# Key and value projections of a cross attention, split over the four column tiles of TensorE

### What is the reference?

```python
def _L0_xattn_ref(q, k, v, Wq, bq, Wk, bk, Wv, bv, Wo, bo):   # q (2, 256, 256), k = v = ctx_512 (2, 4096, 128)
    qh = (q @ Wq + bq).reshape(B, LQ, HEADS, D_K).transpose(0, 2, 1, 3)     # 16 heads of 16
    kh = (k @ Wk + bk).reshape(B, LKV, HEADS, D_K).transpose(0, 2, 1, 3)
    vh = (v @ Wv + bv).reshape(B, LKV, HEADS, D_K).transpose(0, 2, 1, 3)
    scores = jnp.einsum('bhqd,bhkd->bhqk', qh, kh) * scale
    attn = jax.nn.softmax(scores, axis=-1)
    out = jnp.einsum('bhqk,bhkd->bhqd', attn, vh)
    return out.transpose(0, 2, 1, 3).reshape(B, LQ, D_MODEL) @ Wo + bo
...
x = x + _L0_xattn_ref(_layernorm(x), ctx_512, ctx_512, ...)
x = x + _L0_attn_ref(...)
x = x + _L0_ffn_ref(...)
```

### What does the change do?

Each matmul of 128 stationary columns in the two jobs becomes four of 32 columns. Each of the four writes its own 32 partitions of the same PSUM bank and streams the same moving operand as before. Operands, results, banks, semaphores and the order of the jobs stay.

```diff
+COLS = [slice(32 * c, 32 * c + 32) for c in range(4)]
...
                     if kind == "K":
                         b, half = divmod(i // 8, 2)
                         at = 512 * (i % 8)
-                        mm = pe.matmul(o, wk[:, P * half:P * half + P], ctxT[:, b, at:at + 512], start=True, stop=True)
+                        for col in COLS:
+                            mm = pe.matmul(o[col], wk[:, P * half + col.start:P * half + col.stop], ctxT[:, b, at:at + 512],
+                                           start=True, stop=True)
                     if kind == "V":
                         b, half = divmod(i // 8, 2)
                         for q in range(4):
                             t = 4 * (i % 8) + q
-                            mm = pe.matmul(o[:, P * q:P * q + P], ctxT[:, b, P * t:P * t + P],
-                                           wv[:, P * half:P * half + P], start=True, stop=True)
+                            for col in COLS:
+                                mm = pe.matmul(o[col, P * q:P * q + P], ctxT[:, b, P * t + col.start:P * t + col.stop],
+                                               wv[:, P * half:P * half + P], start=True, stop=True)
```

### Where does the old version spend its time?

How to read it: one execution, slowest core, us unless ns; L and a number is a source line. 1 busy time by engine, 2 the same in 40 slices (tenths; PEclk the granted TensorE clock), 3 DMA queues, 4 the chain that set the end, 5 groups by cost and what they waited for, 6 DMA issues and landing times. The chain is left out here.

```text
span 760.2 us, 14905 instructions
## 1 busy us (share of the span) xinstructions
PE 688.4 (91%) x6006; PEld 432.4 (57%) x6006; DVE 507.9 (67%) x949; ACT 450.0 (59%) x656; POOL 93.0 (12%) x164
## 2 busy tenths in 40 slices
PE   5887999999999999999999898899996679769995
PEld 3553455555555555556555455676663545459883
DVE  5688698877788868787898104748663667661223
ACT  2522587777777877777777894534554236532222
POOL 1203310012110023100006200100000100020000
PEclk9987699999999999999999999959997869967998
DMA  8788045356326633664370000050000060000000
GB/s 288 149 126 144 9 60 67 52 75 84 42 44 85 84 43 43 85 84 56 43 135 2 2 2 1 0 206 32 1 2 1 0 221 2 14 3 1 1 1 28
DMA packets 23868, 44.04 MB, mean 58 GB/s; under 512 B 8824, under 2 KB 17272, under 8 KB 20916
## 3 DMA queue, kind: packets, MB, share of 16 engines
q1 hardware_dynamic: 22840, 42.30, 31.1%
q10 hardware_dynamic: 960, 0.79, 0.4%
HBM read 17.13 MB, written 0.52 MB: 23 GB/s over the span
## 5 line engine op out<-in xcount | busy, mean ns | idle before, releaser
L660 DVE TENSOR_REDUCE mx<-ps 128x1 f32<-128x512 f32 x448 | 282.5, 685 | 58.5 <-PE ps L772 57.8
L594 ACT ACTIVATE PT<-ps 128x1024 f32<-128x1024 f32 x256 | 259.7, 1024 | 60.6 <-PE ps L790 60.0
L806 PE MATMUL ps<-PT,Vg 128*32 128x256 f32 x2048 | 160.8, 392 | 0.9 <-issue 0.7
L772 PE MATMUL ps<-stack,QSx 48*128 48x512 f32 x512 | 137.7, 509 | 5.3 <-DVE mx L666 4.0
L790 PE MATMUL ps<-QTx,stack 50*128 50x256 f32 x1024 | 113.6, 288 | 4.8 <-ACT QTx L615 2.5
L790 PEld LDWEIGHTS ps<-QTx,stack 50*128 50x128 f32 x1024 | 104.3, 189 | 21.8 <-ACT PT L594 8.3
L772 PEld LDWEIGHTS ps<-stack,QSx 48*128 48x128 f32 x512 | 55.1, 189 | 105.0 <-DVE mx L660 56.8
L806 PEld LDWEIGHTS ps<-PT,Vg 128*32 128x32 f32 x2048 | 42.3, 108 | 36.7 <-ACT PT L594 2.2
L1524 ACT ACTIVATE PT<-ps 128x1024 f32<-128x1024 f32 x32 | 32.8, 1025 | 31.8 <-PE ps L1352 31.6
L1578 DVE TENSOR_REDUCE Qg<-ps 128x2 f32<-128x512 f32 x64 | 41.1, 683 | 13.8 <-PE ps L1328 13.3
L666 DVE TENSOR_REDUCE mx<-ps 128x2 f32<-128x1024 f32 x32 | 37.4, 1218 | 4.6 <-PE ps L772 4.5
(11 more groups left out here) (284 smaller groups left out, 819.2 us busy)
## 6 DMA issues: line engine op xcount, KB each, us to landing
stack<-kpt SPq DMA_DIRECT2D x180, 128.0 KB, 4.6
ctxn<-in_ctx_dram SPq DMA_DIRECT2D x8, 512.0 KB, 11.1
ctxT<-in_L_ffn_w_dram SPq DMA_DIRECT2D x8, 512.0 KB, 7.4
big<-in_L_ffn_w_dram SPq DMA_DIRECT2D x8, 512.0 KB, 7.5
stack<-kpt SPq DMA_DIRECT2D x20, 64.0 KB, 3.0
kpt<-in_L_attn_Wqkv_w_dram SPq DMA_DIRECT2D x1, 768.0 KB, 4.9
X<-in_x_dram SPq DMA_DIRECT2D x1, 512.0 KB, 4.4
out_dram<-X SPq DMA_DIRECT2D x2, 256.0 KB, 2.1
```

The lines of the kernel that those rows point to most:

```text
L594: act.activation(PTs[s % 4], ST[s % 2], ACT.Exp, scale=SCALE).then_inc(s_probs, 1)
L660: dve.tensor_reduce(mx[:, g % 2, u % 8, u // 8:u // 8 + 1], max_bank(n), AX.X, ALU.max).then_inc(s_max_reduced, 1)
L772: pe.matmul(max_bank(n), QSx[t, g % 2, r // 2, :], stack[t, g % 2, r // 4, 512 * c:512 * c + 512], start=True, stop=True).then_inc(s_max_s ...
L806: mm = pe.matmul(ACC[32 * j:32 * j + 32, 0:L], Vg[:, g % 2, v0:v0 + 32], PTs[s % 4][:, L * j:L * j + L], start=(t == 0), stop=(t == SPG - 1))
```

### How fast was the old version?

| what | value |
|---|---|
| time, median of 3 runs | 761.75 us (758.65 to 769.56) |
| the profiled execution's own time | 761.92 us |
| span of the profiled execution | 760.2 us |
| PE busy | 688.4 us (91%), 6006 matmul instructions |
| PEld busy | 432.4 us (57%), 6006 weight loads |
| DVE busy | 507.9 us (67%) |
| ACT busy | 450.0 us (59%) |
| V projections, L831 | 256 instructions, 35.7 us busy |
| K projections, L826 | 48 instructions, 27.4 us busy |

### What happened to the run time?

Change in run time: -1.1%.

| | before | after |
|---|---|---|
| time, median | 760.93 us (8 runs, 756.31 to 769.56) | 752.98 us (8 runs, 752.16 to 754.12) |
| ratio to before | | 0.9885, 95% interval 0.9854 to 0.9916 |
| span of the profiled execution | 760.2 us | 752.1 us |
| PE matmul instructions | 6006 | 6918 |

The change makes the kernel faster by 1.1%, 8 to 9 us. The first part of the page of the kernel after has busy time, share of the span and instructions of each engine.

A forecast was written before the change was run, and what follows sets the result against it. TensorE was taken to set the pace (88.99 of 90 us busy); V jobs gain 3 us, K jobs lose nearly 1, a gain of 2 to 3 us, some lost where VectorE is waited for: 759 us, range 751 to 773.

The forecast's parts named there:

- the one for V: V projection jobs: each goes from 1.09 to about 0.99 us, 0.10 less; 3 us gained over 32 jobs.
- the one for K: K projection jobs: each goes from 0.96 to about 0.99 us, 0.03 more; nearly 1 us lost over 24 jobs.
- the four column tiles run side by side: Changed projection jobs: four column tiles run side by side as in self attention, eight instructions of 256 columns taking 0.43 us.
- The strongest way to the other side: V jobs: issue and weight loads hold short instructions; each job takes 1.36 us, 0.27 more, the kernel about 770 us.
- the step from a job in column tiles to the line behind it: End of each changed V or K job: TensorE's step to the next form of instruction costs 0.13 us.
- all 32 V jobs count: V projection jobs: 0.10 us less in each of the 32 counts nearly in full, 3 us together.

### Why was the prediction right in its direction and range, and too small in its size?

The prediction said 759 us, a gain of 2 to 3 us, in a range of 751 to 773 us. The kernel took 752.98 us, 8 to 9 us less than before: direction and range held, and the gain was about three times the one forecast. Two terms were missing, the step in front of the jobs and the granted clock. That the terms for the jobs themselves came to a size near the measured one is partly luck: the one for V was too large and the one for K had the wrong sign.

**The main cause.** TensorE sets the pace of the attention (busy for 88.99 of 90 us from 260 to 350 us, before and after), and running the jobs as four matmuls of 32 stationary columns takes 4.3 us from it in the 20 pairs of projection jobs: from the first group's output copy to the last group's it is 326.4 us before and 322.1 after, and 322.0 with the column tiles in the pairs alone. The rest lies outside this stretch. The 16 early jobs give about 1.3 us: with column tiles in them alone the first copy starts at 128.8 us and not at 130.1, at the same granted clock of 0.70 from 48 to 94 us (one trace of each). A granted clock that is at half level less goes with another 2.1 us (1.1 to 3.1). Together that is 7.7 us of the 8 to 9.

**That the four column tiles run side by side, and that short instructions are not held by issue or weight loads: right.** A V pair takes 1.86 us for 64 instructions of 128 columns. Streaming alone, by the 0.43 us that eight instructions of 256 columns took in the self attention, is 4 x 0.43 = 1.72 us, and 0.14 us is left, most of it the step to the next line. The strongest way to the other side, 1.36 us for each V job, did not come about: at full clock a single job took 1.01 us against 1.09. The Trainium skill's page "TensorE: Matmul & The Clock Gate", Part 3 on packing small matmuls, says that weight loads overlap with running matmuls only when the row group differs or the weights go to the background buffer. Here all four tiles use the same 128 rows, and the 64 loads of a pair still leave no time of their own beside the 0.14 us; whether they go to the background buffer no run shows.

**The step into full-width weights: the term that was missing.** The prediction counted the step from a job in column tiles to the line behind it (0.13 us), but not the one before it. The sums of the line ahead are in column tiles already. Before the change they took 0.57 us up to the job's start, and afterwards 0.46, for 0.43 us of streaming by the same measure. Twenty times 0.11 us is 2.2 us, half of what the pairs gave. Another 0.10 us lay behind the first full-width instruction of a pair: in a K pair the second started 0.53 us after the first and the next ones 0.43 us apart, while in column tiles they start 0.43 us apart throughout. That these are steps between forms, and not in the main a saving per matmul, is shown by the kernel that had column tiles only in the second job of each pair: the 0.57 us stayed, a V pair took 2.10 us instead of 1.98 and a K pair 2.06 instead of 1.91, and the attention grew by 2.4 us, although half of the matmuls had been changed. What the engine does in the step no run shows. The section on LDWEIGHTS of the Trainium skill's page "TensorE: Matmul & The Clock Gate" gives columns / 1.2 in ns, an estimate of 107 ns for 128 columns, which is near the 0.11 us of the step. The loads themselves last longer in the traces, 186 to 192 ns for 128 columns and 106 to 110 for 32 (the shortest and the median), but the difference, about 80 ns for 96 columns, agrees with it:

```profile
L831 PEld LDWEIGHTS ps<-wv,ctxT x256: 186/192/334, 31.6 to 401.6; 128*128 128x128 f32 x128
L836 PEld LDWEIGHTS ps<-wv,ctxT x1024: 106/110/178, 32.1 to 395.0; 128*32 128x32 f32 x171
```

**The size of a job: two errors.** The prediction took 1.09 us for a V job before the change, from one that runs alone, and charged every new job 0.13 us for the step to the line behind. But 24 of the 32 V jobs and 16 of the 24 K jobs run in pairs: two V jobs took 1.98 us, 0.99 each, already before, and the step out is paid once for two. So a V job in a pair gained 0.06 us (a pair 1.98 to 1.86) where 0.10 had been forecast, and a K job gained 0.04 (a pair 1.91 to 1.83) where a loss of 0.03 had been. A V job by itself took 1.01 us, near the forecast 0.99. (That 0.99 is 4 x 0.215 + 0.13; with the 0.21 that is written there it would be 0.97.)

**That all 32 V jobs count: right but for a few.** Eight of them run alone before 60 us, and each took 0.08 us less at full clock. From the start of the first (31.62 us before) to that of the sixth it is 14.81 us before and 14.44 after, so five jobs gave 0.37 us, nearly all of their 0.39. The sixth in before:

```profile
46.43 1.16 PE L831 MATMUL ps<-wv,ctxT 128*128 128x128 f32 x8
```

The first and the sixth in after:

```profile
32.09 1.08 PE L836 MATMUL ps<-wv,ctxT 128*32 128x128 f32 x32
46.53 1.08 PE L836 MATMUL ps<-wv,ctxT 128*32 128x128 f32 x32
```

All eight traces agree: 14.80 to 14.82 us with these jobs at full width, 14.44 in column tiles and 14.67 with every second one changed. Behind the sixth TensorE is idle again and again until VectorE has read a pair of maxima (0.3 to 0.9 us at a time), and the sixth and seventh job give nothing: from the sixth to the eighth start it is 9.05 us with full-width jobs and with column tiles, in the traces that are at full clock there.

**The granted clock, not considered.** With the column tiles in the 16 early jobs alone the kernel took 3.6 us less (interval 1.4 to 5.7), though the pairs behind were as before. In the executions whose clock is on record, the mean granted clock was 0.9299 before and 0.9340 after, which by the spread of the kernel before is worth 2.1 us (1.1 to 3.1). With times taken back to an equal clock by that slope, the change gives 6.4 us in the mean, the pairs alone 5.2 (4.4 by the trace) and the early jobs alone 1.3: they add up. How the column tiles come to more clock is open. Before 130 us the granted clock from 48 to 94 us was 0.59 to 0.70 in the four traces with full-width early jobs and 0.70 to 0.85 in the four with column tiles in all or half of them; nothing was run that separates the activity of TensorE from the shift in time. Behind the attention the spans differ by up to 6.9 us from trace to trace, and the three of the kernel before lie rather at the long end (302.5 to 307.3 us against 300.4 to 303.6), so a part of the difference in clock may lie there.

### What carries over to other kernels?

Where TensorE sets the pace, count the changes of form between neighbouring matmuls, and not only each one's streaming: a small full-width job behind work in column tiles cost 0.11 us in front and 0.10 us behind its first instruction, and with only the second job of each pair changed the stretch of the pairs grew by 2.4 us, where changing both saved 4.3. Before two traces are compared as wholes, take the time between two marks in a stretch at full granted clock, where it repeated to 0.1 us here, while the same program's span varied by 7 us.

### What did the runs show of the hardware that was not expected?

- Four column tiles with short streams keep the pace of streaming: 64 float32 matmul instructions of 128 moving columns, each with a weight load of its own, took 1.86 us, 29 ns each.
- A mix of forms was the longest of the three that were run: a V pair took 1.98 us at full width, 1.86 us in column tiles, and 2.10 us with one job of each.
- The same program in three executions stood at half clock for different lengths of time: from 48 to 94 us its granted clock was 0.70 once and 0.59 twice, and the first output copy came 3.7 to 3.9 us later in those two.
